# Two routed mixtures: row loads issued one block earlier in the DMA-issuing queue

**Profiler page.** The page is one execution under the profiler, slowest core; times in us unless marked ns, Lnnn a source line. Parts: engine busy times, 40 slices in busy tenths (PEclk is TensorE's granted clock), DMA queues, the critical chain, the costliest instruction groups (busy, mean ns, idle before and its releaser), DMA issues.

```text
span 784.4 us, 14325 instructions
## 1 busy us (share of the span) xinstructions
PE 643.9 (82%) x4574; PEld 479.0 (61%) x4584; DVE 512.2 (65%) x1095; ACT 367.8 (47%) x735; POOL 204.8 (26%) x302
## 2 busy tenths in 40 slices
PE   2998689999868998999166888888888779899990
PEld 1434456667657888899155455556555568778880
DVE  5898566666655955774483887879988667422223
ACT  1222133333434113676236888889999531233330
POOL 2770002124201561322220111112111407223230
PEclk9999889999957999999688998999999769999996
DMA  8992791000100273886500889988889607488855
GB/s 288 316 309 91 213 148 32 1 0 1 41 0 1 89 227 93 243 244 184 168 1 0 160 185 175 164 168 195 193 191 188 126 1 225 123 241 256 254 186 181
DMA packets 230888, 115.67 MB, mean 147 GB/s; under 512 B 147820, under 2 KB 226348, under 8 KB 230828
## 3 DMA queue, kind: packets, MB, share of 16 engines
q1 hardware_dynamic: 225692, 103.55, 53.8%
q0 software_dynamic: 4032, 11.05, 3.9%
q10 hardware_dynamic: 1104, 0.34, 0.2%
HBM read 62.38 MB, written 31.15 MB: 119 GB/s over the span
## 4 chain that ended last, share of the span: by engine, by line
PE 39%; issue 21%; DMA 12%; DVE 11%; ACT 7%; POOL 7%; SPq 3%; ACTq 0%; POOLq 0%; DVEq 0%
PE psum L836 8%; DMA CT<-rows_by_slot 5%; PE psum L756 4%; POOL nbias L1935 3%; PE psum L847 3%; DMA area<-CT 3%; ACT CT L1238 3%; POOL rows_by_slot L1907 3%; PE psum L594 2%; PE psum L630 2%; PE psum L595 2%; PE psum L681 2%; PE psum L597 2%; PE psum L651 2%; PE psum L790 1%
## 5 line engine op out<-in xcount | busy, mean ns | idle before, releaser
L1749 DVE TENSOR_REDUCE peaks<-psum 128x1 f32<-128x1024 f32 x128 | 154.2, 1221 | 36.3 <-PE psum L919 31.2
L1238 ACT ACTIVATE CT<-psum,nbias,qs 128x1024 int16<-128x1024 f32 x128 | 153.4, 1202 | 19.0 <-DMA area<-CT 9.2
L919 PE MATMUL psum<-keys,area 96*128 96x512 bf16 x256 | 81.7, 402 | 26.4 <-ACT CT L1238 23.3
L836 PE MATMUL psum<-HT,area 128*88 128x128 f32 x832 | 99.3, 273 | 0.0
L836 PEld LDWEIGHTS psum<-HT,area 128*88 128x88 f32 x832 | 93.4, 157 | 0.2
L1914 POOL DMA_INDIRECT outs_by_pick<-area,dsti x52 | 50.6, 973 | 137.4 <-DVE dsti L1624 86.7
L554 PE MATMUL psum<-causal,identb 128*128 128x256 bf16 x422 | 74.4, 291 | 8.8 <-DMA area<-CT 6.0
L1935 POOL TENSOR_SCALAR nbias<-peaks,qs 128x1 f32<-128x1 f32 x128 | 33.9, 265 | 177.8 <-DVE peaks L1749 169.7
L1632 DVE TENSOR_TENSOR HT<-psum,HT 88x256 f32<-88x256 f32 x52 | 21.9, 420 | 88.3 <-ACT HT L1157 88.3
L554 PEld LDWEIGHTS psum<-causal,identb 128*128 128x128 bf16 x422 | 42.5, 104 | 48.4 <-DMA area<-CT 10.5
L847 PE MATMUL psum<-area,HT 88*128 88x256 f32 x208 | 53.7, 380 | 1.1 <-ACT area L1163 1.1
(11 more groups left out here) (250 smaller groups left out, 1299.1 us busy)
## 6 DMA issues: line engine op xcount, KB each, us to landing
area<-gate_up_by_row SPq DMA_DIRECT2D x52, 352.0 KB
area<-down_by_row SPq DMA_DIRECT2D x52, 176.0 KB
CT<-rows_by_slot SPq DMA_DIRECT2D x52, 129.0 KB, 4.2
gate_up_by_row<-in_moe SPq DMA_DIRECT2D x4, 1280.0 KB, 12.7
area<-outs_by_pick SPq DMA_DIRECT2D x16, 256.0 KB, 5.3
rows_by_slot<-CT SPq DMA_DIRECT2D x1, 3712.0 KB, 26.5
wm<-in_moe SPq DMA_DIRECT2D x9, 384.0 KB, 4.2
rows_by_slot<-CT SPq DMA_DIRECT2D x1, 2944.0 KB, 12.3
```

The lines of the kernel that those rows point to most:

```text
L836: last = mm(bank(5 + b % 2)[0:FH, at:at + P], wgu[b % 5][:, g * 2 + k, c * FH:(c + 1) * FH], xTb[b % 3][:, k, :], start=(k == 0), stop=(k ...
L919: last = mm(bank(logit_bank(n, h) + c), QS[:, u, :] if isinstance(u, int) else QS[:, bass.ds(u, 1), :].rearrange("p a c -> p (a c)"), KS[: ...
L1238: f(e16[:, h % 4, :], psum[:, at:at + 2, :].rearrange("p a n -> p (a n)"), ACT.Exp, bias=nbias[:, h % 4:h % 4 + 1], scale=qs[:, u:u + 1] i ...
L1749: red(peaks[:, h % 4:h % 4 + 1], psum[:, at:at + 2, :].rearrange("p a n -> p (a n)"), AX.X, ALU.max, negate=True).then_inc(peak_found, 1)
```

**Starting point.**

| what | before |
|---|---|
| time, median of 3 runs | 784.12 us (783.77 to 785.77) |
| the profiled execution | 786.19 us, span 784.4 us |
| TensorE (PE) busy | 643.9 us, 82% |
| VectorE / ScalarE busy | 512.2 us, 65% / 367.8 us, 47% |
| line of the chain "DMA CT<-rows_by_slot" | 5% of the span |
| stretch 673 to 766 us (second mixture): PE busy, DMA share, rate | 86.28 of 93 us, 0.72, 218 GB/s |
| stretch 336 to 375 us (in the first mixture): PE busy, DMA share, rate | 38.10 of 39 us, 0.72, 201 GB/s |
| granted TensorE clock in both stretches | 1.00 |

**Task.**

```python
combine = jnp.sum(jax.nn.one_hot(top_i, N_EXP, dtype=h.dtype) * top_w[..., None], axis=1)
g = jnp.einsum('th,ehi->eti', h, w_gate_e)
u = jnp.einsum('th,ehi->eti', h, w_up_e)
y = jnp.einsum('eti,eih->eth', jax.nn.silu(g) * u, w_down_e)
routed = jnp.einsum('eth,te->th', y, combine)
```

**Modification.** The loop runs one block further ahead with the rows: four row loads go out ahead of it where three did, and turn b issues the rows of block b+4 where it issued those of b+3. The buffers, the waits of each load (`block_rows` waits for the turn and the destinations of the block four before it) and the place of the weights loads stay as they are.

```diff
                 sp.wait_ge(scattered, (layer + 1) * 16 * B * TOPK)
-                for b in range(3):
+                for b in range(4):
                     block_rows(layer, b)
                 for b in range(BLOCKS[layer]):
-                    if b + 3 < BLOCKS[layer]:
-                        block_rows(layer, b + 3)
+                    if b + 4 < BLOCKS[layer]:
+                        block_rows(layer, b + 4)
                     if b and b + 4 < BLOCKS[layer]:
                         block_weights(layer, b + 4)
```

**After the run.** Run time went down by 1.5%.

The changed kernel took 774.66 us (median of 4 runs, 771.28 to 776.25) against 784.84 us before on the same chip: a ratio of 0.9851, 95% interval 0.982 to 0.9882, so 9 to 14 us less. The profiled execution of the changed kernel took 771.28 us, span 769.5 us, the fastest of the four; before it was 786.19 us, span 784.4 us.

A forecast was written before the change was run, and what follows sets the result against it. The prediction took TensorE's waits for rows, issued behind their block's weights, as the bound: 8 us in the second mixture plus 2 in the first less 1.5 gave 8.5 us saved, 784.1 to 775.6 us, between 772.5 and 780.

The forecast's parts named there:

- read from the chain: Second mixture: rows issued behind their block's weights arrive 6.4 us after the freeing down product, just when their turn is due.
- slack of some 2 us: After the change, rows land 6.4 us after their conditions are met, with about 8.5 us to go.
- All three terms of its sum: Waits saved in the second mixture, 8 us, and in the first, 2 us, less 1.5 us for faster transfers.
- 8 us in the second mixture: TensorE's weight load waits for rows 22 times there, 14.4 us in all, of which 8 cost time.
- 2 in the first: First mixture: 6 waits for rows, 4.2 us, of which some 2 us cost time.
- given back: At 2.84 us a block, transfers must run some 12% faster, taking back 1 to 2 us; 1.5 in the sum.
- 0.3 us as lying under the down product: About 0.3 us of each wait for rows lies under the down product still running and costs no time.
- The way to the other side: Earlier rows stop the queue, weights come about 1 us late in half the first mixture's blocks: 790 us; slower 0.04.
- seldom stops: SyncE's queue: conditions for the rows of b+4 are met before the down product's 2.2 us of issues follow.

**Why the prediction was right.**

The main cause, with its number: in the kernel before, TensorE waited in the second mixture for rows whose transfer SyncE issued only behind the weights of the same block. With the rows sent at the same moment but ahead of those weights, and nothing else new, the second mixture fell from 90.65 to 80.87 us and the first from 74.20 to 71.05, the same as with the change (80.88 and 71.06), and the kernel took 773.1 us.

**What bound the mixtures.** The prediction read from the chain: a down product frees a weights buffer, 2.2 us later the rows go out, 4.2 us later they land, just when their turn is due. That held. With the turn, the hidden layer and the down product (0.44, 1.75 and 0.88 us) it makes a loop of 9.5 us over three blocks, 3.17 a step, against TensorE's own 2.83; the second mixture took 90.65 us for 28 steps, 3.24. In the first, where TensorE has other work between the blocks, only 6 turns waited. With the rows one block later than before the same loop closes over two blocks, and in the one round in which TensorE's granted clock stayed at 1.00 it took 9.27 us, 4.63 a step.

**What the change does to it.** The prediction gave the rows one step more of lead, with a slack of some 2 us. That was right in kind and a little wide in size: in the second mixture, from its seventh block on, the rows went out 5.6 to 6.1 us ahead of their turn and landed after 4.5 us (median of the mixture; 5.0 at most), so some 1.5 us were left. TensorE's weight load waited for rows 22 times in the second mixture before, and after the change only twice, ahead of the first hidden layer. TensorE is now busy in 80.86 of 80.88 us.

**The size.** The prediction was 775.6 us, a gain of 8.5; measured were 774.66 us and a ratio of 0.9851 (interval 0.982 to 0.9882). All three terms of its sum were somewhat off, and all to the same side: the waits were put at 8 us in the second mixture and 2 in the first, and gave 9.8 and 3.1; 1.5 us were to be given back, and nothing was. The mixtures gained 12.9 us where the sum had 8.5. That the time still came within 1 us of the forecast is in part luck: the medians, 784.84 and 774.66, lie only 10.2 us apart, and the stretches outside the mixtures drift by several us from run to run. For each wait of the second mixture the prediction took off 0.3 us as lying under the down product; 14.4 us in 22 waits, of which 9.77 cost time, leave 0.21. What a late turn costs shows in TensorE's instructions of the kernel before (L822 is the turn, L836 the hidden layer; PEld is the weight load):

```profile
681.61 0.36 PEld L822 LDWEIGHTS psum<-consts,CT 128*128 128x128 f32 x2
...
681.82 0.38 PE L822 MATMUL psum<-consts,CT 128*128 128x128 f32 x2
...
682.05 1.91 PE L836 MATMUL psum<-HT,area 128*88 128x128 f32 x16
...
685.47 0.20 PEld L822 LDWEIGHTS psum<-consts,CT 128*128 128x128 f32 x2 [1.05 <-DMA CT<-rows_by_slot]
685.47 0.44 PE L822 MATMUL psum<-consts,CT 128*128 128x128 f32 x2 [0.65 <-DMA CT<-rows_by_slot]
...
685.74 1.91 PE L836 MATMUL psum<-HT,area 128*88 128x128 f32 x16
```

The two hidden layers start 3.69 us apart, 0.86 more than the free step of 2.83. TensorE's own idle time is 0.65 of it; the other 0.21 is overlap that a late turn loses: the weight load of the free turn starts at 681.61, 0.21 us ahead of its matmuls and under the down product, while in the late one both start at 685.47 (in the chain a free turn costs 0.22 us and a late one 0.44). TensorE's idle time for rows was 4.8 us in the second mixture; with 0.22 for each of 22 late turns that makes 9.6, and 9.77 were measured. In the first, 2.0 and 6 times 0.22 make 3.3, and 3.14 were measured.

**What was to be given back.** The prediction let faster transfers take back 1 to 2 us. They took nothing: at 245 GB/s and a share of 0.81, where it was 219 and 0.72, the rows landed 0.2 us later (median 4.5, against 4.3), which the longer lead covered, and TensorE stood still for 0.02 us in the second mixture.

**The way to the other side.** The prediction feared that the earlier rows load would stop the queue for VectorE's destinations, behind the key work of the first mixture, and hold up the weights. It does stop there, and "seldom stops", as the prediction had it, was too mild for this mixture. SyncE's waits in it (300 to 373 us), changed kernel:

```profile
SPq L466 <- DVE dsti L1624: 14.4, 9, 4.9
SPq L467 <- PE psum L822: 1.7, 2, 1.4
SPq L458 <- PE psum L847: 0.5, 2, 0.3
```

The queue waited 14.4 us for destinations, and next to nothing for the down products that free the weights buffers; before, it waited 16.2 us for those and not at all for destinations. It waits at another place, no weights came late for a hidden layer, and the first mixture got 3.14 us shorter.

**Where the gain reaches the end.** Each mixture alone kept its own part: with the change in the second alone the kernel's ratio was 0.9857, in the first alone 0.9963. The stretch between the mixtures wandered from 297 to 304 us over six profiled runs whatever was changed; its cause is open, and it is the largest uncertainty left in the whole time.

**What to carry to other kernels.**

When an in-order queue issues several loads for a step, follow the loop from the event that frees a buffer, through every issue ahead of the load that is needed first, to its landing and its use, and divide it by the blocks it spans; if that is more than the compute step, it is the bound, although no engine and no transfer is busy all the time. Then reorder before buying lead: the small load that is needed first goes ahead of the large ones that have slack, and here that alone gave all that the longer lead gave. Price a late matmul by when the next one of its kind starts, since here the waits in the list (14.4 us) overstated it by what ran beside them, and TensorE's idle time (4.8 us) understated it by the overlap that was lost; 9.8 us were measured.

**What the runs showed of the hardware that was not expected.**

Waits of TensorE's weight load for rows, of up to 1.2 us, left the granted clock at 1.00 in both mixtures of the kernel before. With the rows one block later TensorE stood still for 3.54 us at a time; in the 4.7 us behind such a wait the granted clock was 0.64, so it fell from 2.4 to 1.2 GHz for part of it, and over the second mixture it was 0.81. TensorE was busy 108.23 us there for work that took 85.21 before, so that by this count some 23 of the 61.5 us that this mixture lost were the clock's and not the wait's. The Trainium skill, "TensorE: Matmul & The Clock Gate", section "HAM oscillation — how this bites in real kernels", tells of a loop in which every wait for a transfer drops the array back to half speed, so that the next short piece of work starts slow. The trace agrees: the hidden layer took 3.37 us right behind the wait of 3.54, and 1.91 in the kernel before.
